# Tokenizer stage: decay exponents by TensorE from three bf16 parts, the exponential taken from the banks, tables in another order

**Profiler page.** The page is one execution under the profiler, slowest core; times in us unless marked ns, Lnnn a source line. Parts: engine busy times, 40 slices in busy tenths (PEclk is TensorE's granted clock), DMA queues, the critical chain, the costliest instruction groups (busy, mean ns, idle before and its releaser), DMA issues. The chain is left out here.

```text
span 1605.5 us, 32631 instructions
## 1 busy us (share of the span) xinstructions
PE 1436.2 (89%) x12318; PEld 932.7 (58%) x12318; DVE 1226.7 (76%) x2367; ACT 950.9 (59%) x2331; POOL 586.3 (37%) x607
## 2 busy tenths in 40 slices
PE   2199689999999999999978888789999799999997
PEld 2078456677776666777655766566665344444442
DVE  8999367777777777777725166269998899999996
ACT  6589368888778888878723143278885332233331
POOL 1000045545544555544400000037777533333332
PEclk9599799999999999999977799899999999999999
DMA  3023623333233333333272064367774344544443
GB/s 89 5 67 93 180 85 100 109 98 97 97 108 112 122 98 98 97 98 99 87 224 86 1 201 168 96 191 214 230 216 130 84 100 106 99 98 106 100 99 84
DMA packets 235645, 183.44 MB, mean 114 GB/s; under 512 B 166112, under 2 KB 167520, under 8 KB 235488
## 3 DMA queue, kind: packets, MB, share of 16 engines
q1 hardware_dynamic: 235488, 181.36, 39.7%
HBM read 94.18 MB, written 59.87 MB: 96 GB/s over the span
## 5 line engine op out<-in xcount | busy, mean ns | idle before, releaser
L1165 PE MATMUL al_ps<-w,al_xT 128*128 128x512 f32 (+2 forms) x1024 | 350.9, 496 | 0.0
L1165 PEld LDWEIGHTS al_ps<-w,al_xT 128*128 128x128 f32 x1024 | 192.0, 192 | 126.9 <-issue 107.3
L2323 POOL TENSOR_TENSOR ff_zq<-ff_z,ff_back 128x1024 bf16<-128x1024 fp8e4 x64 | 122.6, 1916 | 210.8 <-DVE ff_z L2347 210.8
L2289 ACT ACTIVATE ff_sg<-af_ps 128x1024 f32<-128x1024 f32 x64 | 65.5, 1024 | 148.7 <-PE af_ps L2372 148.7
L858 POOL TENSOR_TENSOR al_qv<-al_qv,al_qe 128x512 f32<-128x512 f32 x48 | 63.1, 1315 | 219.5 <-PE al_ps L1228 219.5
L2372 PE MATMUL af_ps<-wuT,xqT 128*128 128x512 bf16 x512 | 123.0, 383 | 7.2 <-DVE ff_z L2339 5.2
L2393 PE MATMUL af_ps<-wdT,ff_zT 128*128 128x512 bf16 x512 | 122.9, 383 | 6.6 <-DMA ff_zT<-ff_zq 6.6
L2372 PE MATMUL af_ps<-wgT,xqT 128*128 128x512 bf16 x512 | 121.0, 379 | 1.8 <-ACT ff_sg L2289 1.8
L2143 PE MATMUL af_ps<-ag_w,ag_aT 128*128 128x512 f32 x256 | 112.6, 593 | 1.7 <-ACT af_ps L1979 1.7
L992 ACT ACTIVATE al_p<-al_ps,al_mx 128x64 f32<-128x64 f32 x512 | 107.8, 355 | 0.0
L843 POOL TENSOR_TENSOR al_qk<-al_r 128x512 f32<-128x512 f32 x64 | 82.3, 1287 | 69.1 <-DVE al_r L1040 68.8
(11 more groups left out here) (321 smaller groups left out, 3273.6 us busy)
## 6 DMA issues: line engine op xcount, KB each, us to landing
al_hx<-h_s SPq DMA_DIRECT2D x36, 256.0 KB, 2.7
o_s<-al_o SPq DMA_DIRECT2D x32, 272.0 KB, 2.2
h_s<-tk_w SPq DMA_DIRECT2D x16, 512.0 KB, 3.8
v_s<-al_v SPq DMA_DIRECT2D x32, 256.0 KB, 2.3
k_s<-al_kT SPq DMA_DIRECT2D x32, 256.0 KB, 2.5
q_s<-al_qT SPq DMA_DIRECT2D x32, 256.0 KB, 2.8
lt_k<-k_s SPq DMA_DIRECT2D x16, 512.0 KB, 5.2
lt_v<-v_s SPq DMA_DIRECT2D x16, 512.0 KB, 3.8
```

Source lines behind the costliest of these rows:

```text
L1165: ins = pe.matmul(out, xT[:, T, k], w[:, k, cols], start=False, stop=True, skip_group_check=True)
L2289: act.activation(sg[:, u], gate.rearrange("p b n -> p (b n)"), ACT.Silu).then_inc(sg_r.sem, 1)
L2323: pool.tensor_tensor(zq[:, u].rearrange("p (k s) -> p k s", s=QB), z8[:, u].rearrange("p (k s) -> p k s", s=QB), back[:, u, :, None].to_br ...
```

**Old kernel.**

| | us |
|---|---|
| median of 3 runs | 1601.83 (1601.72 to 1602.25) |
| span of the profiled execution | 1605.5 |
| VectorE busy, 24.0 to 37.2 / 37.2 to 54.8 / 54.8 to 78.7 | 12.98 / 17.60 / 23.73 |
| ScalarE busy in the same stretches | 10.28 / 17.54 / 8.78 |
| TensorE busy in the same stretches | 5.93 / 1.01 / 2.07 |
| VectorE / ScalarE / TensorE busy, 78.7 to 172.0 (the loop) | 84.24 / 78.39 / 91.57 |

**Reference program.**

```python
def _kernel(C_ri, log_dt, B_ri, inv_A_real, A_imag, L):      # L = 512
    C = C_ri[..., 0] + 1j * C_ri[..., 1]                      # C_ri is x, (16, 256, 64, 2)
    B = B_ri[..., 0] + 1j * B_ri[..., 1]
    A = -jnp.exp(inv_A_real) + 1j * A_imag
    ...
    dt = jnp.exp(log_dt)
    dtA = A * dt[:, None]
    Ct = B[None] * C / (1.0 - dtA / 2) * dt[:, None]
    dA = (1.0 + dtA / 2) / (1.0 - dtA / 2)
    dA_log = jnp.log(dA)
    l = jnp.arange(L, dtype=jnp.float32)
    V = jnp.exp(dA_log[:, :, None] * l)
    K = 2.0 * jnp.einsum('chn,hnl->chl', Ct, V).real
    return K

def reference(x, ...):
    h = _L0_tok_ref(x, ..., 512)
    h = h + _L0_attn_ref(_layernorm(h, axis=-1), ...)
    h = h + _L0_ffn_ref(_layernorm(h, axis=-1), ...)
    return h
```

**Change tried.** The real part of the logarithm (`r`) is split by GpSimd into three bf16 parts. They go to DRAM and come back with chunk and token on 48 partitions (`decay`), and TensorE multiplies them by `col`, which holds the values of a, two matmuls of 48x128 by 48x512 a chunk into a pair of banks, three pairs in turn. ScalarE takes the exponential from the banks into ER, in 16 passes in place of 8, with the first chunk's rounding among them; VectorE no longer forms the exponents. The exponential of the W table now comes ahead of the two sines of W, and VectorE combines the W table in another order (eight full-size operations as before). The loop's first R waits for all 16 passes.

```diff
--- before.py
+++ after.py
@@ -152,6 +152,12 @@
         HEAD = 3 * NCH // 4
         chunks = [slice(0, HEAD), slice(HEAD, NCH)]
         col = nat[:, 16:20].rearrange("p k a n -> p (k a n)").bitcast(BF16).rearrange("p (t a) -> p t a", t=CH)
+        decay = L[:, 1, 1].rearrange("p t m -> p (t m)").bitcast(BF16)[:, 0:NCH * P].rearrange(
+            "p (c e n) -> p c e n", c=NCH, e=2)
+        dpart = [L[:, 1, 1].rearrange("p t m -> p (t m)")[:, 1024 + NST * i:1024 + NST * (i + 1)].bitcast(BF16).rearrange(
+            "p (a n) -> p a n", a=2) for i in range(PARTS)]
+        drest = L[:, 1, 1].rearrange("p t m -> p (t m)")[:, 1280:1280 + 2 * NST].rearrange("p (a n) -> p a n", a=2)
+        WT = L[:, 0, 1].rearrange("p t (m b) -> p (t m) b", b=8)
         neg = iar[:].rearrange("p a n -> p (a n)").bitcast(BF16)[:, 0:P]
         sn = xin[:, 0].rearrange("p c n -> p (c n)").rearrange("p (u t a) -> p u t a", u=2, t=CH)
         nf = xin[:, 1, 0:8].rearrange("p c n -> p (c n)")
@@ -188,6 +194,10 @@
         s_xtr = sem("tk_xtr")
         s_ev = sem("tk_ev")
         s_er0 = sem("tk_er0")
+        s_r = sem("tk_r")
+        s_dparts = sem("tk_dparts")
+        s_decayw = sem("tk_decayw")
+        s_decay = sem("tk_decay")
         s_er = sem("tk_er1")
         s_wph = sem("tk_wph")
         s_wsn = sem("tk_wsn")
@@ -229,9 +239,17 @@
             sp.dma_start(K.bias_rows[:, gate0 + H:], bias[gate0:].partition_broadcast(P)).then_inc(K.s_bias, 16)
             sp.dma_start(K.bias_rows[:, gate0:gate0 + H], A["L0_attn_b_gate"].partition_broadcast(P)
                          ).then_inc(K.s_bias, 16)
+            sp.wait_ge(s_dparts, PARTS)
+            for i in range(PARTS):
+                sp.dma_start(turn_d[PARTS + i].rearrange("(a p) n -> p a n", p=P), dpart[i]).then_inc(s_decayw, 16)
             sp.wait_ge(s_parts, PARTS)
             for i in range(PARTS):
                 sp.dma_start(turn_d[i].rearrange("(a p) n -> p a n", p=P), part[i]).then_inc(s_turnw, 16)
+            sp.wait_ge(s_decayw, 16 * PARTS)
+            for i in range(PARTS):
+                for e in range(2):
+                    sp.dma_start(decay[CH * i:CH * i + CH, :, e],
+                                 turn_d[PARTS + i].rearrange("(c t) n -> t c n", t=CH)).then_inc(s_decay, 16)
             sp.wait_ge(s_turnw, 16 * PARTS)
             sp.wait_ge(s_lead, 6)
             for i in range(PARTS):
@@ -271,14 +289,18 @@
                 act.activation(X[:, ri, a * P:(a + 1) * P, 4 * q:4 * q + 4],
                                ps[(k + 2) % 8].rearrange("p (q t) -> p t q", q=4), ACT.Copy).then_inc(s_ev, 1)
 
+            act.wait_ge(s_wph, 1)
+            act.activation(WA, WA, ACT.Exp).then_inc(s_wsn, 1)
             for w in range(2):
                 act.wait_ge(s_wph, 2 + w)
                 act.activation(W[:, w], W[:, w], ACT.Sin, scale=-TWO_PI, bias=tau[:, 1 + w:2 + w]).then_inc(s_wsn, 1)
-            act.wait_ge(s_wph, 1)
-            act.activation(WA, WA, ACT.Exp).then_inc(s_wsn, 1)
-            for k in range(8):
-                act.wait_ge(s_er0, k + 1)
-                act.activation(ER[:, 32 * k:32 * k + 32], ER[:, 32 * k:32 * k + 32], ACT.Exp).then_inc(s_er, 1)
+
+            def decays(ch):
+
+                act.wait_ge(s_er0, ch + 1)
+                act.activation(ER[:, CH * ch:CH * ch + CH].rearrange("p t a -> p (t a)"),
+                               pw[:, 2 * (ch % 3):2 * (ch % 3) + 2].rearrange("p k n -> p (k n)"), ACT.Exp
+                               ).then_inc(s_er, 1)
 
             def rounded(ch):
 
@@ -315,7 +337,10 @@
                 ins.then_inc(hs_ready, 1)
 
             act.wait_ge(s_xd, 4)
-            rounded(0)
+            for ch in range(NCH):
+                decays(ch)
+                if ch == NCH // 2:
+                    rounded(0)
             sines(0)
             rounded(1)
             for ch in range(NCH):
@@ -331,6 +356,18 @@
         @block.gpsimd
         def _(pool):
 
+            r = nat[:, 24]
+            pool.wait_ge(s_r, 1)
+            pool.tensor_copy(dpart[0], r).then_inc(s_dparts, 1)
+            pool.wait_ge(s_dparts, 1)
+            pool.tensor_tensor(drest, r, dpart[0], ALU.subtract).then_inc(s_r, 1)
+            pool.wait_ge(s_r, 2)
+            pool.tensor_copy(dpart[1], drest).then_inc(s_dparts, 1)
+            pool.wait_ge(s_dparts, 2)
+            pool.tensor_tensor(drest, drest, dpart[1], ALU.subtract).then_inc(s_r, 1)
+            pool.wait_ge(s_r, 3)
+            pool.tensor_copy(dpart[2], drest).then_inc(s_dparts, 1)
+            pool.wait_ge(s_dparts, 3)
             pool.wait_ge(s_parts, PARTS)
             pool.memset(col[64:65], 1.0).then_inc(s_col, 1)
             pool.wait_ge(s_wph, 2)
@@ -396,7 +433,7 @@
 
             r, u, s1, s2 = (nat[:, k] for k in (24, 25, 23, 2))
             dve.wait_ge(s_act, 4)
-            st.mark(dve.tensor_scalar(r, nat[:, 10], 0.5, None, ALU.mult))
+            dve.tensor_scalar(r, nat[:, 10], 0.5, None, ALU.mult).then_inc(s_r, 1)
             st.mark(dve.tensor_tensor(s1, ay, ax, ALU.is_gt))
             st.mark(dve.tensor_scalar(s2, x, 0.0, None, ALU.is_lt))
             st(dve.tensor_scalar(u, nat[:, 11], 1.0 / (2 * math.pi), None, ALU.mult))
@@ -444,22 +481,20 @@
                 st(dve.tensor_scalar(W[:, w], WB, c("off_w")[:, w:w + 1], ROUND, ALU.add, ALU.add))
                 dve.scalar_tensor_tensor(W[:, w], W[:, w], ROUND, WB, ALU.subtract, ALU.subtract
                                          ).then_inc(s_wph, 1)
-            dve.wait_ge(s_xtr, 16)
-            for k in range(8):
-                t0 = 32 * k
-                dve.tensor_tensor(ER[:, t0:t0 + 32], par[:, 0, t0:t0 + 32, None].to_broadcast([P, 32, 64]),
-                                  c("iota_a")[:, None, :].to_broadcast([P, 32, 64]), ALU.mult).then_inc(s_er0, 1)
-            dve.wait_ge(s_wsn, 3)
-            for w in range(2):
-                st(dve.tensor_tensor(W[:, w], W[:, w], WA, ALU.mult))
             g_re = par[:, 2, :, None].to_broadcast([P, TOK, 8])
             g_im = par[:, 3, :, None].to_broadcast([P, TOK, 8])
-            st.mark(dve.tensor_tensor(Pb[:, 0], W[:, 0], g_re, ALU.mult))
-            st.mark(dve.tensor_tensor(WA, W[:, 1], g_im, ALU.mult))
-            st.mark(dve.tensor_tensor(Pb[:, 1], W[:, 1], g_re, ALU.mult))
-            st(dve.tensor_tensor(WB, W[:, 0], g_im, ALU.mult))
-            st(dve.tensor_tensor(Pb[:, 0], Pb[:, 0], WA, ALU.add))
-            dve.tensor_tensor(Pb[:, 1], Pb[:, 1], WB, ALU.subtract).then_inc(s_pb, 1)
+            dve.wait_ge(s_wph, 3)
+            dve.wait_ge(s_wsn, 1)
+            st.mark(dve.tensor_tensor(WB, WA, g_re, ALU.mult))
+            st(dve.tensor_tensor(WA, WA, g_im, ALU.mult))
+            dve.wait_ge(s_wsn, 2)
+            st.mark(dve.tensor_tensor(Pb[:, 0], W[:, 0], WB, ALU.mult))
+            dve.wait_ge(s_wsn, 3)
+            st(dve.tensor_tensor(WT, W[:, 1], WA, ALU.mult))
+            st.mark(dve.tensor_tensor(Pb[:, 0], Pb[:, 0], WT, ALU.add))
+            st(dve.tensor_tensor(Pb[:, 1], W[:, 1], WB, ALU.mult))
+            st(dve.tensor_tensor(WT, W[:, 0], WA, ALU.mult))
+            dve.tensor_tensor(Pb[:, 1], Pb[:, 1], WT, ALU.subtract).then_inc(s_pb, 1)
             dve.wait_ge(s_pb, 1)
             dve.wait_ge(s_ev, 16)
 
@@ -473,7 +508,8 @@
                                       Pb[:, k, t0:t0 + CH, None, :].to_broadcast([P, CH, BATCH, 8]), ALU.mult
                                       ).then_inc(l_ready, 1)
                 dve.wait_ge(sin_ready, ch + 1)
-                dve.wait_ge(s_er, ch // 2 + 1)
+                if ch == 0:
+                    dve.wait_ge(s_er, NCH)
                 dve.tensor_tensor(R[:, u], sn[:, u], ER[:, t0:t0 + CH], ALU.mult).then_inc(r_ready, 1)
 
         @block.tensor
@@ -495,9 +531,18 @@
                     ins = pe.transpose(ps[(k + 2) % 8][:, j * P:(j + 1) * P], xdup[:, ri, a, 4 * q + j], ident)
                 ins.then_inc(s_xtr, 1)
             pe.wait_ge(s_ev, 16)
-            pe.wait_ge(s_turn, 64 * PARTS)
-            pe.wait_ge(s_lead, 6)
-            pe.wait_ge(s_col, 3)
+            pe.wait_ge(s_decay, 32 * PARTS)
+            pe.wait_ge(s_col, 2)
+
+            def exponents_of(ch):
+
+                if ch >= 3:
+                    pe.wait_ge(s_er, ch - 2)
+                for k in range(2):
+                    ins = pe.matmul(ps[2 * (ch % 3) + k], decay[0:CH * PARTS, ch].rearrange("p e n -> p (e n)"),
+                                    col[0:CH * PARTS, 8 * k:8 * k + 8].rearrange("p t a -> p (t a)"),
+                                    start=True, stop=True)
+                ins.then_inc(s_er0, 1)
 
             def turns_of(ch):
 
@@ -537,9 +582,17 @@
                     ins = pe.transpose(ps[4 + j // 4][:, (j % 4) * P:(j % 4) * P + P], mid[:, ch % 2, j], ident)
                 ins.then_inc(tr_ready, 1)
 
+            for ch in range(3):
+                exponents_of(ch)
+            pe.wait_ge(s_turn, 64 * PARTS)
```

(7 more changed lines are left out.)

**Estimate beforehand.** VectorE bounded the first stage, products starting at 78.74; then ScalarE's chain from about 47.5: 13.3 + 1.28 + 1.02 to 65.4, with R's 1.22 and handovers near 67. Gain about 11.7 us: 1590.2 us, range 1587.0 to 1595.0.

**After the run.** Change in run time: -0.69%.

The changed kernel takes 1592.9 us (median of 4, 1590.87 to 1594.3) against 1602.04 us for the kernel before in the same comparison, 9.1 us less by the medians. The ratio estimated from the runs is 0.9931, 95% interval 0.9912 to 0.995, which is 8 to 14 us less.

A forecast was written before the change was run, and what follows sets the result against it.

The forecast's parts named there:

- VectorE's tables end near 55.5 and L near 60: First stage, VectorE: without 17.70 us of exponent products, eight table operations (about 18.1 us) start near 37.2; L takes 4.5 us.
- The path moves to ScalarE, because R waits for all sixteen passes: Before the chunk loop: VectorE alone would allow products at 61.5, but R waits for all sixteen decays from ScalarE.
- Three chunks early, the other thirteen from about 47.5: ScalarE does three chunks early from six banks; thirteen follow TensorE's turn matmuls, which wait for transfers and end at 46.8.
- Thirteen passes at 1.02 us, 13.3 in all: ScalarE's 128x1024 passes at the sine pass's price; table load 1.28 and first sines 1.02 follow, ending at 65.4.
- TensorE just keeps up with 1.01 us a pair: Two exponent matmuls per chunk cost what the turn pair did, 1.01 us, so TensorE just keeps up with ScalarE.
- The loop's first matmuls may find a higher clock: Start of the chunk loop: the only possible change to an otherwise unchanged loop; no size given.
- The loop's gain reaches the end: A barrier closes the first stage, so what the loop's start gains, about 11.7 us, should reach the end.
- A slower kernel: Thirteen chunks at about 2.5 us, turn transfers some 6 us late: products near 91, kernel about 1614 us; chance slower 0.03.

**Why the prediction was right.**

The prediction was 1590.2 us, 11.7 us less; the tokenizer became 12.0 us shorter in the traces, and the time fell by 9.1 us (interval 8 to 14) to 1592.9. The main cause: VectorE no longer forms the decay exponents, 17.70 us of work that stood directly on the path to the first product. With the exponents left on VectorE and only the new order of the tables put in, the kernel took 1603.95 us (ratio 1.0008, 0.9994 to 1.0021) and its first products started at 78.59 us, like those of the kernel before (78.74); with the exponents on TensorE and the tables in their old order it took 1592.52 us (0.994, 0.9921 to 0.9958), products at 66.91. The new order of the tables is worth 0.45 us at the loop's start in these profiled executions (66.46 against 66.91), and the times do not show it: it lets VectorE begin without waiting for ScalarE, but ScalarE's sines make it wait later anyway. It should count once ScalarE is earlier: in the old order VectorE's L ended at 65.62, so the loop could hardly start before 66.9 however early the sines came, while in the new order L ended at 60.64. No run put the old order together with an earlier ScalarE.

Step by step:

- *VectorE's tables end near 55.5 and L near 60.* Right but for 0.6 us: 56.11 and 60.64. The eight operations took 18.2 us (18.1 forecast) but started 0.7 us late, at 37.91. Some 0.5 us of that arose further up, while GpSimd splits the real part: the same small operations of VectorE took 3.09 us there and 2.56 in the kernel before. VectorE was 0.15 us late already ahead of them; that has no cause shown.
- *The path moves to ScalarE, because R waits for all sixteen passes.* Right: VectorE sat idle 4.45 us until the sines, which ScalarE takes behind the passes (the last one ended at 62.72). With nine chunks' exponents issued ahead of the turn matmuls (the first chunk's phases, which wait for transfers) instead of three, so that ScalarE did not idle 3.5 us, the products started at 61.78 instead of 66.46 and the kernel took 1585.1 us (0.9892, 0.987 to 0.9914).
- *Three chunks early, the other thirteen from about 47.5.* The split was right, the moment a microsecond early: 48.54, since the turn matmuls came 0.7 us later and the first exponent pair had to run behind them.
- *Thirteen passes at 1.02 us, 13.3 in all.* Too dear: 12.1 us. 1.02 us is what one pass takes alone; in a row one starts about every 0.92 us (5.61 for six: 5.61 - 1.02 = 4.59, over 5). That the first sines ended at 65.05, where 65.4 was forecast (the terms add up to 65.3), and the products came at 66.46 instead of 67, is in part luck: a start 1.0 us too early and passes 1.2 us too dear nearly cancelled.
- *TensorE just keeps up with 1.01 us a pair.* It does keep up, but the price was wrong in the same way: 1.01 us is one pair of matmuls alone, and at that price TensorE, not ScalarE, would have set the pace of passes that start every 0.92 us. In a row nine pairs took 7.86 us, one every 0.85 us (7.86 - 1.03 for the last pair = 6.83, over 8). So ScalarE's passes follow each other without gaps, and it is TensorE that waits for banks: 1.96 us up to 57.29, until a pass freed a pair.
- *The loop's first matmuls may find a higher clock.* They did not: the first 32 products took 3.68 us at a granted clock of 0.50, before 3.62. The clock rose to 1.00 4.0 us behind the first product, before 3.4 us. In the two variants whose loop took 101.5 us instead of 100.7 (the old order of the tables, and nine chunks ahead) it rose only 5.7 us behind it; that fits the longer loop, and no run took it apart.
- *The loop's gain reaches the end.* At the barrier behind the stage 12.0 of 12.28 us are left. Past it the code is the same, and its length in one profiled execution of each of the five kernels (before, changed, three variants) was 1420.6 to 1430.2 us in no order that follows from what was changed, so the gap between 12.0 and 9.1 is within what such executions scatter; no part of it was traced to the change. In the variants the difference has either sign: 10.8 us at the barrier and 10.2 in the time with the old order, 15.9 and 17.6 with nine chunks ahead.

A slower kernel was to come from a rotation of three pairs of banks that fails to overlap, and from gathers of the decay parts that delay the turn transfers by some 6 us. The rotation overlapped, as the passes without gaps show. The transfers were issued from 39.60 on instead of 38.92 and the turn matmuls came at 46.51 instead of 45.78, 0.7 us later, which is what VectorE was late.

On the price of a change of ScalarE's function table the Trainium skill (ScalarE: Activation LUTs, What ACT_TABLE_LOAD costs) states 1283 ns for the load, and about 1380 ns for a drain beside it. The trace agrees with the first, 1.28 us; the second does not show: the seven passes end at 62.72, the load starts at 62.74 and the sines at 64.03, 1.31 us in all. With the drain, by an estimate from that page's figure, the products would have started about 1.4 us later than they did; the measurement decides.

**What to carry to other kernels.**

Price work taken off an engine by the next engine that must arrive at the same place: of the 17.70 us that left VectorE 12.28 reached the loop's start, because ScalarE's chain arrived 4.45 us behind VectorE, and VectorE's own work had started 0.8 us later than the exponent products before (37.91 against 37.12). In such a chain, look for a producer that waits, in its program order, for something that the consumer does not yet need: TensorE's turn matmuls stood ahead of exponents that were ready to run, and moving six chunks of them ahead took away 3.5 us of ScalarE's idle time; the loop then started 4.68 us earlier, of which the other 1.1 us came from unchanged work further up. For many equal instructions in a row, use the spacing of a run of them, not the duration of one.

**What the runs showed of the hardware.**

GpSimd's small operations slow VectorE's. In the kernel after, the timeline has the same VectorE line once beside a GpSimd operation and once without:

```profile
17.18 0.43 POOL L367 TENSOR_TENSOR tk_l<-tk_l 128x128 f32<-128x128 f32 x1
17.27 0.48 DVE L443 TENSOR_TENSOR tk_nat<-tk_nat 128x128 f32<-128x128 f32 x1
17.67 0.29 POOL L369 CAST tk_l<-tk_l 128x128 bf16<-128x128 f32 x1
...
18.40 0.29 DVE L443 TENSOR_TENSOR tk_nat<-tk_nat 128x128 f32<-128x128 f32 x1
```

0.48 us against 0.29. From the start of the operation that halves the real part to the start of the one behind these lines VectorE took 3.07 to 3.09 us in the three profiled kernels with the five GpSimd operations and 2.56 us in the two without them, so it falls behind by about 0.5 us, and what follows on it with it. The Trainium skill (SBUF — State Buffer, SBUF: two separate sides) says that GpSimd and VectorE share a pair of ports, which one of them holds for a whole instruction, also when a VectorE operation with two inputs from SBUF meets a GpSimd operation that reads SBUF. The trace agrees that the one slows the other, with these two durations. That it blocks the other for the whole instruction they do not show: VectorE's operation ended 0.14 us behind GpSimd's (17.75 and 17.61), less than the 0.29 us that it takes alone. No run here took GpSimd's operations away alone.

TensorE's clock stayed at its lower level through the exponents. The view of stages of the kernel after (length, then busy time and count of TensorE, weight loads, VectorE, ScalarE, GpSimd; granted clock; DMA share, GB/s):

```profile
46.40:61.10 14.70, 12.63 (x29) 2.95 (x30) 14.10 (x7) 12.53 (x14) 0.00 (x0) 0.50 0.01 2
66.40:70.20 3.80, 3.74 (x33) 3.44 (x34) 3.80 (x2) 2.05 (x2) 0.00 (x0) 0.50 0.00 0
```

With TensorE shown busy for 12.63 of 14.70 us the granted clock was 0.50 of full speed, the level of 1.2 GHz, and so it was for the first products. ScalarE's passes, one every 0.92 us, followed each other without gaps all the same, as TensorE made a pair of banks every 0.85 us; behind the first of these passes the low clock cost them nothing.
